# Audio tower on one core: x in rows of six tokens, turned with a stride; attention weights issued by GpSimd; w1's correction later in the order

## The chip, the cores and the metric

One NeuronCore of a Trainium2 chip. The time is the device time of one execution, in microseconds; the profile's span is the part of it that the trace covers. TensorE is PE in the rows, its weight load PEld, VectorE is DVE, ScalarE is ACT, GpSimd is POOL, SyncE is SP.

## The reference

x has 8 sequences of 750 tokens by 64 channels, all float32. Three layers follow one another:

```
h = tanh(tanh(x @ W_in0 + b) @ W_in1 + b)            # mixer, along channels
h = |core| * h * h
h = tanh(tanh(h @ W_out1 + b) @ W_out0 + b)
h = conv(h, 15 taps, stride 2)                       # 750 tokens -> 375
n = layernorm(h); q, k, v = n @ Wq.T, n @ Wk.T, n @ Wv.T
h = h + (relu(causal(q @ k.T)) / max(row, 1)) @ v @ Wo.T
n = layernorm(h); gates = softmax of the top 2 of n @ gate_w + gate_b, of 16 experts
moe = sum over both of gate * (relu(n @ w1[e] + b1[e]) @ w2[e] + b2[e])
h = h + layernorm(n + moe) * gamma + beta
```

## The kernel before

The 8 sequences are taken in four groups g = 0 to 3 of two sequences. Stages carry the names of the plan's steps: `T g.s` is step s of the mixer and convolution of group g, `A g.s` of attention and gating, `E`, `in` and `out` are the experts, `b` their bias, `F` the last layernorm, `H` the residual with beta, `S 0.s` the setup of weights, `W 0.n` is n matmuls on the identity whose result is not used (`keep_warm`; each is two rows of the trace).

The order of each engine is written out by hand in the table `plan` (lines 289 to 331) and `walk` issues it. Engines work strictly in that order; semaphores tie them together. A step that waits holds up all that stands behind it on its engine.

- **T.0** turns x: `x_in[g]` has tokens on 125 partitions and is turned in six transposes on TensorE, each of two tokens by 64 channels, into two PSUM banks (line 919). VectorE (group 0, L713) or ScalarE (groups 1 to 3, L479) copies them to `buf_a`, which then holds the even tokens on the lower 64 partitions and the odd ones on the upper. Group 0 is loaded with six neighbouring tokens on a partition; transpose c of it yields tokens 6p + 2c, so that VectorE puts the columns in order while it copies. Groups 1 to 3 are loaded so that partition p holds tokens of three distant blocks, two at a time (512 bytes a piece), and need no reordering.
- **T.1 to T.3** are three matmul steps (L935 and L944) with ScalarE's tanh (L466 and L473), then a square (T.2: VectorE in group 0, ScalarE L476 in the others). **T.4** is the fourth (L951), with the bias added by VectorE (L734, L727) and tanh on ScalarE (L487, L482). **T.5** is the convolution by matmuls (L962) and the copy `ut` (L491). **T.6** turns its result (L970), copies it (`hres`, L494) and takes moments on VectorE (L641, L644). **T.8** is `xv` (L745).
- **A.1** is the product with `w_qk` (L980, copy L500), **A.2** and **A.3** the logits (L994, masks L762 on VectorE, relu L509 on ScalarE), **A.4** attention times values (L1004, copy L513), **A.5** the product with `w_vo` (L1010) and on VectorE `h` (L768) and its moments, **A.6** a power on GpSimd, **A.7** `xa` (L782), **A.8** and **A.9** the turn and the gate logits, **A.9 to A.11** the top 2 on VectorE, **A.12** the turn of the gates, which SyncE writes to DRAM and reads back broadcast to 64 partitions (`gate_all`, L381).
- **E0.e** (e = 0 to 3) makes the first four experts' inputs without that round trip (L849, L904). `gate g.e` makes the others (L861). `in g.e` is 8 rows at L1064, then ScalarE's relu (L540); `out g.e` is 8 rows at L1078.
- `in 1.2` waits for `cent_F` of group 0 (VectorE's F0.2, L818), because both use one PSUM bank.

Setup: S0.8 turns the bias vectors and scales a weight by |core|, S0.1 turns wo, S0.4 centres wq, wk, wv (L674, L676), S0.2 multiplies them, S0.5 takes the convolution's matrix from `band`, which ScalarE's queue fetches (S0.3, L449). S0.10 to S0.13 subtract `w1_last` (the last row of each expert's w1, broadcast to 63 partitions) from w1 on VectorE (L705), after which SyncE copies w1 to the upper partitions (L394). S0.10 waits until w1 and w1_last are both loaded. The last row goes through DRAM first (`last_row`, L404), and SyncE waits for that (`ld_row`) ahead of `w1_last` (L414).

Of the kernel before, what the change touches and what calls it, by code (L numbers as in the profile page):

```python
# [42 lines left out]
def audio_tower(nc, x, w_in, b_in, w_out, b_out, core, filt, wq, wk, wv, wo,  # L43
                gate_w, gate_b, w1, b1, w2, b2, gamma, beta, out):
    B, T, D = x.shape
# [12 lines left out]
    with ctx:  # L58
# [125 lines left out]
        def conv_banks(g):  # L184
# [111 lines left out]
                in0.14 in0.15 A2.4 out0.14 out0.15 A2.5 in1.0 in1.1 F0.1 out1.0 out1.1 in1.2 in1.3 A2.8 in1.4
                out1.2 A2.9 A3.1 in1.5 in1.6 out1.3 b1.0 in1.7 out1.4 in1.8 out1.5 out1.6 A2.12 in1.9 A3.2 in1.10
                out1.7 A3.3 in1.11 in1.12 out1.8 A3.4 in1.13 out1.9 A3.5 out1.10 in1.14 out1.11 in1.15 out1.12
                out1.13 out1.14 out1.15 in2.0 A3.8 in2.1 F1.1 A3.9 out2.0 in2.2 in2.3 out2.1 in2.4 out2.2 in2.5
                out2.3 b2.0 in2.6 out2.4 A3.12 in2.7 out2.5 in2.8 out2.6 in2.9 out2.7 in2.10 out2.8 in2.11 out2.9  # L300
# [18 lines left out]
                A2.7 gate1.4 gate1.5 F0.3 gate1.6 F0.4 A2.9 gate1.7 A2.10 gate1.8 A2.11 gate1.9 F0.6 gate1.10 H2.0
                A3.2 gate1.11 gate1.12 gate1.13 A3.3 gate1.14 gate1.15 gate2.0 gate2.1 A3.5 gate2.2 gate2.3 A3.7  # L320
                F1.0 gate2.4 H3.0 gate2.5 F1.2 F1.4 A3.9 F1.3 gate2.6 A3.10 gate2.7 A3.11 gate2.8 F1.6 gate2.9
                gate2.10 gate2.11 gate2.12 gate2.13 gate2.14 gate2.15 gate3.0 gate3.1 gate3.2 gate3.3 F2.0 gate3.4
                gate3.5 F2.2 F2.4 F2.3 gate3.6 gate3.7 gate3.8 F2.6 gate3.9 gate3.10 gate3.11 gate3.12 gate3.13
# [791 lines left out]
```

## Time and profile before

| | |
|---|---|
| time, median of 3 runs | 171.78 us (171.33 to 173.0) |
| time of the profiled execution | 171.33 us |
| its span | 169.6 us, so 1.73 us lie around it |
| TensorE busy | 151.3 us (89%) |
| VectorE, ScalarE, GpSimd busy | 102.6, 90.8, 27.5 us |
| DMA | 17.02 MB, mean 100 GB/s |
| mean granted clock of TensorE | 0.98 |

A busy engine is one that has an instruction under way; rows of TensorE overlap, so the increments between starts tell more than the durations. "Idle before" stands in square brackets with what ended it. The page's largest groups are the experts: L1064 with 55.0 us and L1078 with 53.4 us of TensorE.

### The profile page before, as it was taken

How to read it: one execution, taken by the hardware profiler on the slowest of the kernel's cores; microseconds unless marked ns; L12 is line 12 of the kernel's file. 1: busy time of each engine (PE TensorE's matmuls, PEld its weight loads, DVE VectorE, ACT ScalarE, POOL GpSimd, SP SyncE). 2: the span in 40 equal slices, each digit the busy share in tenths (PEclk: the TensorE clock that was granted, in tenths of full speed). 3: DMA queues.
4: the chain of work that ended last, by engine and by line, in shares of the span. 5: the costliest groups of instructions: out<-in, count | busy, mean ns of one | idle time of the engine just before them, and what ended most of it. 6: DMA issues, size and time to landing. Idle time of an engine off the chain costs nothing.

```text
span 169.6 us, 4124 instructions
## 1 busy us (share of the span) xinstructions
PE 151.3 (89%) x1550; PEld 86.9 (51%) x1550; DVE 102.6 (61%) x418; ACT 90.8 (54%) x149; POOL 27.5 (16%) x45
## 2 busy tenths in 40 slices
PE   5996989989899999999969999999999999999600
PEld 5875745559745555344525544545544443577400
DVE  0424262889798787813788965689964367540151
ACT  2261569986665436555445564456566655566310
POOL 7950030030033330000033000030300003000030
PEclk9999999999999999999999999999999999999975
DMA  3164478510017920007893026784023698200002
GB/s 99 43 119 95 126 183 156 122 33 0 4 40 210 252 70 0 4 11 168 240 234 98 6 57 141 220 246 135 4 59 83 206 251 203 47 4 0 0 0 45
DMA packets 16792, 17.02 MB, mean 100 GB/s; under 512 B 8418, under 2 KB 12967, under 8 KB 16709
## 3 DMA queue, kind: packets, MB, share of 16 engines
q1 hardware_dynamic: 15609, 16.22, 37.7%
q0 software_dynamic: 320, 0.09, 1.2%
q10 hardware_dynamic: 844, 0.46, 0.9%
q8 instruction: 12, 0.20, 0.5%
q14 instruction: 7, 0.06, 0.1%
HBM read 15.27 MB, written 0.97 MB: 96 GB/s over the span
## 4 chain that ended last, share of the span: by engine, by line
PE 56%; issue 15%; SPq 10%; DMA 6%; DVE 5%; POOL 2%; ACT 2%; POOLq 1%; DVEq 0%; ACTq 0%
PE z L1064 19%; PE y L1078 19%; DMA w_s<-in_L_ffn_w_dram 6%; SPq L342 5%; PE a L994 3%; PE a L1004 3%; SPq L408 2%; PE z L962 2%; PE a L1025 2%; PE z L1040 2%; PE a L1010 2%; PE a L980 1%; DVE w_s L705 1%; SPq L414 1%; PE y L1086 1%
## 5 line engine op out<-in xcount | busy, mean ns | idle before, releaser
L540 ACT ACTIVATE hid<-z 128x750 f32<-128x750 f32 x64 | 50.2, 796 | 32.9 <-PE z L1064 20.6
L1064 PE MATMUL z<-xg,w_s 64*64 64x375 f32 x512 | 55.0, 482 | 1.9 <-issue 1.2
L1078 PE MATMUL y<-hid,w_s 64*64 64x375 f32 x512 | 53.4, 478 | 0.0
L861 DVE TENSOR_TENSOR xg<-xa_t,gate_all 128x375 f32<-128x375 f32 x60 | 31.6, 545 | 17.4 <-PE z L1064 9.0
L1078 PEld LDWEIGHTS y<-hid,w_s 64*64 64x64 f32 x512 | 22.1, 132 | 16.8 <-issue 11.7
L1064 PEld LDWEIGHTS z<-xg,w_s 64*64 64x64 f32 x512 | 19.3, 132 | 21.4 <-issue 14.5
L592 POOL TENSOR_TENSOR stat_A<-stat_A,minus_half 125x6 f32<-125x6 f32 x4 | 6.2, 1561 | 57.9 <-DVE stat_A L773 57.9
L592 POOL TENSOR_TENSOR stat_F<-stat_F,minus_half 125x6 f32<-125x6 f32 x4 | 5.8, 1439 | 51.1 <-DVE stat_F L651 51.1
L762 DVE SCALAR_TENSOR_TENSOR attn<-a,causal_cap 125x125 f32<-125x125 f32 (+1 forms) x16 | 5.3, 350 | 8.9 <-PE a L994 8.5
L598 POOL TENSOR_TENSOR stat_t<-stat_t,minus_half 125x6 f32<-125x6 f32 x4 | 5.9, 1485 | 27.3 <-DVE stat_t L740 27.3
L874 PE MATMUL a<-ident 128*128 128x128 f32 x44 | 7.9, 333 | 1.6 <-POOL ident L555 1.6
L874 PEld LDWEIGHTS a<-ident 128*128 128x128 f32 x44 | 6.9, 237 | 2.5 <-POOL ident L555 1.6
L814 DVE TENSOR_TENSOR y_t<-y,y_t 128x375 f32<-128x375 f32 x4 | 2.2, 548 | 8.8 <-ACT y_t L529 8.8
L994 PE MATMUL a<-q_t,ut 64*125 64x375 f32 (+2 forms) x48 | 7.2, 405 | 0.0
L509 ACT ACTIVATE attn<-a 125x250 f32<-125x250 f32 (+1 forms) x16 | 5.1, 328 | 3.0 <-PE a L994 1.9
L768 DVE SCALAR_TENSOR_TENSOR h<-a,stat_t,hres 125x64 f32<-125x64 f32 x24 | 5.0, 274 | 1.7 <-PE a L1010 1.7
L1004 PE MATMUL a<-attn,xv 125*64 125x375 f32 (+2 forms) x48 | 6.0, 382 | 0.0
L833 DVE SCALAR_TENSOR_TENSOR y_out<-scaled,stat_F,h 125x64 f32<-125x64 f32 x24 | 5.0, 279 | 1.4 <-POOL stat_F L592 1.4
L994 PEld LDWEIGHTS a<-q_t,ut 64*125 64x125 f32 x48 | 3.9, 182 | 3.6 <-ACT attn L509 1.8
L438 ACT ACTIVATE csq_F<-cent_F 125x384 f32<-125x384 f32 x4 | 2.1, 523 | 6.6 <-DVE cent_F L818 6.6
L1040 PE MATMUL z<-centring,y_t 128*125 128x128 f32 x24 | 3.6, 287 | 2.1 <-DVE y_t L814 1.3
L1004 PEld LDWEIGHTS a<-attn,xv 125*64 125x64 f32 x48 | 3.1, 136 | 4.3 <-issue 2.5
(170 smaller groups left out, 191.7 us busy)
## 6 DMA issues: line engine op xcount, KB each, us to landing
gate_all<-gates_dram SPq DMA_DIRECT2D x54, 187.5 KB, 4.1
x_in<-in_x_dram SPq DMA_DIRECT2D x6, 187.5 KB
gate_all<-gates_dram SPq DMA_DIRECT2D x12, 93.8 KB, 2.8
out_dram<-y_out SPq DMA_DIRECT2D x7, 93.8 KB
w_s<-in_L_ffn_w_dram SPq DMA_DIRECT2D x1, 512.0 KB, 11.5
w_s<-w_s SPq DMA_DIRECT2D x4, 128.0 KB, 2.4
w_last<-last_row SPq DMA_DIRECT2D x1, 504.0 KB
w_s<-in_L_ffn_w_dram SPq DMA_DIRECT2D x1, 504.0 KB
```

The lines of the kernel that those rows point to most:

```text
L342: eng.dma_start(dst, src[p0:p1]).then_inc(x_in_ready[g], 32 // (len(cuts) - 1))
L540: act.activation(hid[:, n % HID], z_pair[e % 2][:, :, 0:TO], ACT.Relu).then_inc(hid_ready.sem, 1)
L592: nc.gpsimd.tensor_tensor(stat[k][:, 2, :], stat[k][:, 1, :], minus_half[:], ALU.pow).then_inc(ln_rstd[k].sem, 1)
L598: nc.gpsimd.tensor_tensor(stat_t[g][:, 2, :], stat_t[g][:, 0, :], minus_half[:], ALU.pow).then_inc(ln_rstd["T"].sem, 1)
L762: nc.vector.scalar_tensor_tensor(out=dst, in0=src, scalar=0.0, in1=cap, op0=ALU.max, op1=ALU.min).then_inc(diag_ready.sem, 1)
L861: nc.vector.tensor_tensor(xg[:, n % XG], xa_t[g % 2][:], gate_all[:, e], ALU.mult).then_inc(xg_ready.sem, 1)
L874: mm(a0[:, 0:P], ident[:], ident[:], start=True, stop=True)
L994: ins = mm((a0, a1)[b][0:TOK, at:at + (NR - m) * TOK], ut[g][f, m * TOK:(m + 1) * TOK], q_t[f, m * TOK:TO], start=True, stop=True)
L1004: ins = mm(a0[b * D:(b + 1) * D, m * TOK:TO], xv1[g][:, PAIR * m + b, :], attn[:, b, at[m]:at[m] + (NR - m) * TOK], start=m == 0, stop=m = ...
L1040: ins = mm(z[0][0][0:TOK, r * P:(r + 1) * P], y_t[:, 1, r * TOK:(r + 1) * TOK], centring[:], start=True, stop=True)
L1064: ins = mm(z[e % 2][b][q, 0:TO], w1_s[f, e, q], xg[f, n % XG], start=True, stop=True)
L1078: ins = mm(y[h][b * D:(b + 1) * D, 0:TO], w2_s[q, e, :], hid[q, (E * g + e) % HID, b], start=e == 0, stop=e == E - 1)
```

## The change

- All groups are loaded with six neighbouring tokens on a partition (1,536 bytes a piece). The transposes write their PSUM columns with a stride of three, so that the tokens come out in order, and VectorE's copy of group 0 is a plain one.
- wq, wk, wv and wo are issued by GpSimd, behind its third fill, in place of SyncE.
- SyncE issues group 1's x ahead of W_out, then groups 2 and 3, and only then `last_row`, b1 and w1; then it waits for the last row and issues `w1_last` and w2.
- The plan is written anew: W0.4, 2, 5, 4, 2 (17 unused matmuls) become W0.3, 3, 1 (7); T1.0 to T1.2 of group 1 stand between steps of group 0; S0.1 and S0.2 stand earlier; on VectorE S0.10 to S0.13 stand behind T1.4 as well; the first expert starts ahead of E0.1; around group 1's first experts VectorE makes four gates ahead of F0.2 and A2.5.

```
 "tensor":
-    T0.0 W0.4 S0.8 T0.1 W0.2 T0.2 W0.5 T0.3 W0.4 T0.4 S0.1 W0.2 T0.5 S0.2 T1.0 T0.6 A0.1 T2.0 T3.0 A0.2
-    T1.1 T2.1 A0.3 T1.2 T3.1 A0.4 T2.2 T1.3 A0.5 T3.2 T2.3 T1.4 T3.3 T2.4 A0.8 T3.4 A0.9 T1.5 T2.5 T3.5
-    A1.1 T1.6 T2.6 T3.6 A0.12 E0.0 E0.1 A1.2 in0.0 E0.2 in0.1 E0.3 A1.3 in0.2 out0.0 out0.1 A1.4 out0.2
+    T0.0 S0.8 W0.3 T0.1 W0.3 T0.2 S0.1 T1.0 S0.2 T0.3 T1.1 W0.1 T0.4 T1.2 T0.5 T2.0 T3.0 T0.6 A0.1 T1.3
+    T2.1 A0.2 T1.4 A0.3 T2.2 T3.1 A0.4 T1.5 A0.5 T3.2 T1.6 T2.3 T3.3 T2.4 T3.4 A0.8 A0.9 A1.1 T2.5 T3.5
+    T2.6 T3.6 A0.12 E0.0 A1.2 in0.0 E0.1 A1.3 E0.2 in0.1 E0.3 A1.4 in0.2 in0.3 A1.5 in0.4 out0.0 out0.1
 ...
-    ... in0.11 out0.10 in0.12 out0.11 A1.12 in0.13 A2.2 out0.12 out0.13 A2.3 in0.14 in0.15 A2.4 out0.14
-    out0.15 A2.5 in1.0 in1.1 F0.1 out1.0 out1.1 in1.2 in1.3 A2.8 in1.4 out1.2
+    ... in0.12 in0.13 A1.12 out0.10 A2.2 in0.14 in0.15 out0.11 out0.12 out0.13 out0.14 A2.3 out0.15 in1.0
+    A2.4 in1.1 F0.1 A2.5 out1.0 in1.2 in1.3 out1.1 in1.4 out1.2 in1.5 out1.3 b1.0 in1.6 A2.8
 "scalar":
-    S0.0 S0.3 T0.1 T0.2 T0.3 T0.4 T0.5 T1.0 T0.6 A0.1 T2.0 T3.0 A0.2 T1.1 T2.1 A0.3 T1.2 T3.1 A0.4 T2.2
+    S0.0 S0.3 T0.1 T0.2 T1.0 T0.3 T1.1 T0.4 T1.2 T0.5 T2.0 T3.0 T0.6 A0.1 T1.3 T2.1 A0.2 A0.3 T1.4 T2.2
+    A0.4 T3.1 T1.5 T3.2 T1.6 T2.3 T3.3
 "vector":
-    T0.0 S0.6 S0.8 T0.2 S0.5 S0.4 T0.4 S0.1 S0.2 S0.14 T0.6 A0.2 T0.8 A0.3 S0.10 S0.11 S0.12 S0.13 A0.5
-    T1.4 A0.7 T2.4 H0.0 T3.4 A0.9 A0.10 A0.11 E0.0 E0.1 T1.6 E0.2 T1.8 E0.3 A1.2 T2.6 A1.3 T2.8 T3.6
-    gate0.4 ... A2.3 gate1.0 gate1.1 gate1.2 F0.0 A2.5 F0.2 gate1.3 A2.7 gate1.4
+    T0.0 S0.6 S0.4 S0.1 S0.8 T0.2 S0.2 S0.5 T0.4 S0.14 T0.6 A0.2 T0.8 T1.4 A0.3 S0.10 S0.11 S0.12 S0.13
+    A0.5 T1.6 A0.7 T1.8 T2.4 H0.0 T3.4 A0.9 A0.10 A0.11 E0.0 T2.6 E0.1 A1.2 E0.2 T2.8 E0.3 A1.3 T3.6
+    gate0.4 ... gate1.0 A2.3 gate1.1 F0.0 gate1.2 gate1.3 gate1.4 gate1.5 F0.2 F0.4 A2.5 gate1.6
 def load_x:
-    if g:
-        src = x[PAIR * g + b].rearrange("(c p s) d -> p c s d", c=NR, s=2)
-        ...
 sync:
     w_tok <- w_in
+    load_x(sp, 1, b)  for b in 0, 1
     w_tok <- w_out
-    last_row <- w1;  load_x(sp, 1, b);  w_in3 <- wq, wk, wv;  wo_s <- wo
     load_x(sp, g, b)  for g in 2, 3
+    last_row <- w1;  w1_s <- b1;  w1_s <- w1
     sp.wait_ge(ld_row, 16)
     w1_last <- last_row
-    w1_s <- b1;  w1_s <- w1
     w2_s <- w2
 gpsimd:
     nc.gpsimd.memset(w_tok[:], 0.0).then_inc(zeroed, 1)
+    w_in3 <- wq, wk, wv;  wo_s <- wo
 vector, T.0 of group 0:
-    dst = buf_a[g][:, halves[h]].rearrange("q (p c) -> q c p", c=NR)
-    src = banks_of(g)[h][:, 0:HT].rearrange("q (c p) -> q c p", p=TOK)
-    nc.vector.tensor_copy(dst, src).then_inc(xt_ready.sem, 1)
+    nc.vector.tensor_copy(buf_a[g][:, halves[h]], banks_of(g)[h][:, 0:HT]).then_inc(xt_ready.sem, 1)
 tensor, T.0:
-    ins = nc.tensor.transpose(banks[b][:, c * TOK:(c + 1) * TOK],
+    ins = nc.tensor.transpose(banks[b][:, c:HT:NR],
                               x_in[g][:, b, 2 * c:2 * c + 2, :].rearrange("p s d -> p (s d)"),
                               ident[0:TOK, 0:TOK])
```

## Rows read from the trace of the kernel before

**Rows 1.** Stretch; busy PE, PEld, DVE, ACT, POOL; granted clock, DMA share, GB/s.

```profile
14.50:24.00 9.50, 6.86 (x53) 5.25 (x52) 4.47 (x25) 4.30 (x8) 0.90 (x1) 1.00 0.46 135
36.00:48.35 12.35, 10.99 (x90) 9.63 (x89) 10.66 (x52) 7.73 (x16) 1.64 (x2) 1.00 0.02 5
48.35:82.00 33.65, 33.65 (x344) 16.23 (x346) 22.31 (x107) 18.03 (x33) 5.57 (x4) 1.00 0.42 105
82.00:90.00 8.00, 6.05 (x65) 2.90 (x61) 7.50 (x30) 3.85 (x6) 1.56 (x1) 1.00 0.91 236
...
164.00:168.00 4.00, 0.00 (x0) 0.00 (x0) 1.26 (x6) 0.00 (x0) 0.87 (x1) 0.50 0.15 31
```

**Rows 2.** Timeline of TensorE: start, length, line, tiles, idle before it.

```profile
15.64 0.24 PE L886 MATMUL a<-ident,wo_s 64*64 64x64 f32 x1 [1.08 <-DMA wo_s<-in_L_attn_Wo_dram]
17.14 1.52 PE L962 MATMUL a<-conv_w,buf_b 125*128 125x122 f32 x12 [0.61 <-ACT buf_b L487]
22.65 0.83 PE L919 MATMUL y<-ident,x_in 125*128 125x125 f32 x6 [0.81 <-DMA x_in<-in_x_dram]
```

**Rows 3.** Timeline of VectorE in the first 20 us.

```profile
5.44 1.29 DVE L713 COPY buf_a<-y 128x375 f32<-128x375 f32 x2 [4.25 <-PE y L919]
...
14.05 0.36 DVE L688 COPY conv_w<-band 125x128 f32<-125x128 f32 x2 [2.83 <-DMA band<-filt_pad]
15.24 0.34 DVE L674 TENSOR_REDUCE w_sum<-w_in 64x3 f32<-64x192 f32 x1 [0.83 <-DMA w_in<-in_L_attn_Wv_dram]
...
15.89 1.01 DVE L734 TENSOR_TENSOR buf_b<-y,bias_last 125x384 f32<-125x384 f32 x2
```

**Rows 4.** Timeline of all engines around w1's correction and the first expert.

```profile
30.13 2.49 DVE L705 TENSOR_TENSOR w_s<-w_s,w_last 63x512 f32<-63x512 f32 x4 [2.59 <-DMA w_s<-in_L_ffn_w_dram]
...
30.77 0.92 PE L1010 MATMUL a<-w_vo,u_t 128*125 128x128 f32 x6
...
32.54 1.23 DVE L768 SCALAR_TENSOR_TENSOR h<-a,stat_t,hres 125x64 f32<-125x64 f32 x6
...
48.35 0.86 PE L1064 MATMUL z<-xg,w_s 64*64 64x375 f32 x8
```

**Rows 5.** Timeline of the stretch from 81 to 87 us.

```profile
81.94 0.55 DVE L861 TENSOR_TENSOR xg<-xa_t,gate_all 128x375 f32<-128x375 f32 x1 [1.12 <-DMA gate_all<-gates_dram]
...
86.12 0.55 DVE L818 TENSOR_TENSOR cent_F<-z,xn 125x384 f32<-125x384 f32 x1
...
86.77 1.49 PE L1064 MATMUL z<-xg,w_s 64*64 64x375 f32 x16 [1.18 <-issue]
```

**Rows 6.** Timeline of the DMA queues (SPq, ACTq, POOLq issue).

```profile
6.00 1.04 SPq L342 DMA_DIRECT2D x_in<-in_x_dram  x2
...
10.69 6.89 SPq L342 DMA_DIRECT2D x_in<-in_x_dram  x4
...
19.83 0.29 SPq L417 DMA_DIRECT2D w_s<-in_L_ffn_w_dram  x1
```

**Rows 7.** Timeline of an issue by GpSimd and of ScalarE's issue of band.

```profile
7.54 0.50 POOL L581 DMA_DIRECT2D gate_s<-in_L_ffn_gate_b_dram  x1
...
7.94 0.36 ACTq L449 DMA_DIRECT2D band<-filt_pad  x1
```

**Rows 8.** Stretches again, columns as in rows 1; DMA share and GB/s are last.

```profile
14.50:20.00 5.50, 3.67 (x33) 3.01 (x32) 2.52 (x10) 1.52 (x4) 0.00 (x0) 1.00 0.35 106
...
22.50:30.00 7.50, 7.35 (x70) 3.76 (x74) 2.35 (x9) 6.19 (x12) 1.36 (x1) 1.00 0.84 160
```

**Rows 9.** Groups by line up to 48.35 us: count, busy, mean ns, idle before.

```profile
L473 ACT ACTIVATE buf_a<-z,vec_cols 128x750 f32<-128x750 f32 x4 | 3.7, 913 | 0.2 <-PE z L944 0.2
...
L641 DVE BATCH_NORM_STATS2 halves_T<-hres 125x6 f32<-125x64 f32 x12 | 1.7, 212 | 1.6 <-ACT hres L494 1.6
...
L919 PE MATMUL z<-ident,x_in 125*128 125x125 f32 x12 | 1.7, 275 | 0.0
...
L644 DVE BATCH_NORM_AGGREGATE mean_var_T<-halves_T 125x2 f32<-125x6 f32 x12 | 1.0, 155 | 0.1
```

More of the change, by code:

```diff
@@ L296, in audio_tower @@
[L296 to L300, printed above, removed]
@@ new lines, in audio_tower @@
+                A2.3 out0.15 in1.0 A2.4 in1.1 F0.1 A2.5 out1.0 in1.2 in1.3 out1.1 in1.4 out1.2 in1.5 out1.3 b1.0
+                in1.6 A2.8 out1.4 in1.7 A3.1 A2.9 out1.5 in1.8 out1.6 in1.9 out1.7 in1.10 out1.8 in1.11 out1.9
+                in1.12 A2.12 out1.10 in1.13 A3.2 out1.11 in1.14 out1.12 out1.13 in1.15 out1.14 A3.3 out1.15 in2.0
+                A3.4 in2.1 F1.1 A3.5 out2.0 in2.2 in2.3 out2.1 out2.2 in2.4 out2.3 in2.5 in2.6 b2.0 A3.8 out2.4
+                in2.7 A3.9 out2.5 in2.8 out2.6 in2.9 out2.7 in2.10 out2.8 in2.11 out2.9 A3.12 out2.10 in2.12
@@ L319, in audio_tower @@
[L319 to L323, printed above, removed]
@@ new lines, in audio_tower @@
+                gate1.5 F0.2 F0.4 A2.5 gate1.6 gate1.7 A2.7 gate1.8 gate1.9 H2.0 gate1.10 F0.3 gate1.11 A2.9 A2.10
+                gate1.12 A2.11 gate1.13 F0.6 gate1.14 gate1.15 A3.2 gate2.0 A3.3 gate2.1 F1.0 gate2.2 gate2.3
+                gate2.4 gate2.5 F1.2 F1.4 A3.5 gate2.6 gate2.7 A3.7 gate2.8 gate2.9 H3.0 gate2.10 F1.3 A3.9
+                gate2.11 A3.10 gate2.12 A3.11 gate2.13 F1.6 gate2.14 gate2.15 gate3.0 gate3.1 F2.0 gate3.2 gate3.3
+                F2.2 gate3.4 F2.4 gate3.5 F2.3 gate3.6 gate3.7 gate3.8 F2.6 gate3.9 gate3.10 gate3.11 gate3.12
@@ L325, in audio_tower @@
+                gate3.13 gate3.14 gate3.15 F3.0 F3.2 F3.4 F3.3 F3.6""",
             "gpsimd": """
@@ L401, in _ @@
             for b in range(PAIR):
+                load_x(sp, 1, b)
+            for b in range(PAIR):
                 sp.dma_start(w_tok[b * D:(b + 1) * D, 2:4, b * D:(b + 1) * D],
                              w_out.rearrange("n d m -> d n m")).then_inc(ld_out, 16)
-            sp.dma_start(last_row[:], w1[:, DX, :]).then_inc(ld_row, 16)
-            for b in range(PAIR):
-                load_x(sp, 1, b)
-            for i, w in enumerate((wq, wk, wv)):
-                sp.dma_start(w_in3[:, i, :], w).then_inc(ld_attn, 16)
-            sp.dma_start(wo_s[:], wo).then_inc(ld_turn, 16)
             for g in (2, 3):
@@ L412, in _ @@
                     load_x(sp, g, b)
+            sp.dma_start(last_row[:], w1[:, DX, :]).then_inc(ld_row, 16)
+            sp.dma_start(w1_s[DX:D].rearrange("h e f -> h (e f)"), b1.rearrange("e f -> (e f)").unsqueeze(0)).then_inc(ld_b1, 16)
+            sp.dma_start(w1_s[0:DX], w1[:, 0:DX, :].rearrange("e h f -> h e f")).then_inc(ld_w1, 16)
             sp.wait_ge(ld_row, 16)
@@ L557, in _ @@
             nc.gpsimd.memset(w_tok[:], 0.0).then_inc(zeroed, 1)
+            for i, w in enumerate((wq, wk, wv)):
+                pool.dma_start(w_in3[:, i, :], w).then_inc(ld_attn, 16)
+            pool.dma_start(wo_s[:], wo).then_inc(ld_turn, 16)
             nc.gpsimd.memset(w_qk[:], 0.0).then_inc(zeroed, 1)
```

35 lines of the change are left out of this document (14 added, 21 removed).

## The prediction

> **What bounds the kernel now.** I read the busy time by stretch first. From 48.35 to 82 us TensorE is busy without a break [rows 1]; there it works through experts, and a change pays only if the experts start sooner or a later gap closes. Two places have gaps. The start: TensorE is busy for 6.86 of the 9.5 us from 14.5 to 24 and for 10.99 of 12.35 from 36 to 48.35, together 4.0 us idle, and some of its busy time there is the unused matmuls. And 82 to 90 us, with 1.95 us idle [rows 1].
>
> The timeline says what the idle time waits for. TensorE stands 1.08 us for wo, and the convolution of group 0 begins only at 17.14 [rows 2], because VectorE's bias of T0.4 stands behind S0.4, which waits for wv: L688 is done at 14.4, L674 runs at 15.24, L734 at 15.89 [rows 3]. The turn of group 3 waits 0.81 us for x [rows 2]. At 27.5 us VectorE runs into w1 and stands 2.59 us; the correction then takes 2.49 us, and `h` of A0.5 starts at 32.54, 0.85 us after L1010 ended at 31.69 [rows 4]. The first expert starts at 48.35 [rows 4].
>
> At 82 to 90 us `in 1.2` waits for `cent_F`, which VectorE makes at 86.12, after the 3.3 us of A2.5; L1064 then starts at 86.77, idle 1.18 us before [rows 5].
>
> **The change, part by part.**
>
> *SyncE's order.* The two loads of group 1 start to be issued at 6.00, those of groups 2 and 3 at 10.69, and the latter hold SyncE for 6.89 us; w1 is issued only at 19.83 [rows 6]. In the new order group 1 stands right behind W_in, at about 3.4 us, groups 2 and 3 behind W_out at 6.2 (four issues at the 0.52 of the first two), w1 at about 9.3. While x alone moves, the rate is flat at 106 GB/s and a share of 0.35 [rows 8]. I use that rate for x in the new form too: 375 KB of group 1 take 3.6 us and land at about 9.3; the 750 KB of the others take 7.2 and land at 16 to 16.5. The last row queues behind them, comes back at about 17.5, and only then is w1_last issued. From 22.5 to 30 us w1_last, w1 and w2 moved at 160 GB/s [rows 8], 1,520 KB in 9.5 us. So w1 and w1_last land between 22 and 26.5. VectorE reaches S0.10 at about 26 in the walk below: the wait of 2.59 us goes, with between 0 and 4 us to spare. Were w1 later than 27.4, every microsecond would count.
>
> The flat rate has a rule behind it. The Trainium skill, DMA: Bandwidth & Descriptors, section "Why a DMA increments its semaphore by 16 and not by 1", says that a DMA uses the largest number of engines up to 16 that divides its outer dimension. For 125 partitions that is 5 of 16, which the share of 0.35 bears out [rows 8]; by the rule longer rows leave x on these five engines, so it speaks against a gain from the wider load itself.
>
> *Attention weights by GpSimd.* An issue takes GpSimd 0.50 [rows 7]; four put off its fills and the later loads by 2 us. Those end before VectorE and TensorE ask for them. The weights leave at 2.0 to 4.2 us and are needed at 8.5 to 10. Both waits, 1.08 [rows 2] and 0.83 [rows 3], go.
>
> *The strided turns.* 24 transposes, 275 ns a row where they follow each other [rows 9]. No row shows TensorE writing PSUM with a stride. Bounds: no cost (VectorE's copy L713, which writes with that stride, takes 0.65 a half [rows 3], near a plain one), and three times the duration, 1.6 us a group and 6.4 in all. I take zero, by the nearest row. The plain copy of group 0 saves some 0.2 us behind other work. Below zero nothing can go, since no column is dropped.
>
> *The plan, walked* with durations of the rows and 0.05 to 0.1 us a hand-over:
> - T0.1 and T0.2 stay where they are (T0.2 at 9.0; W0.3 fills what is won). S0.1 at 9.9, T1.0 at 10.1, S0.2 at 11.0, T0.3 at 11.5: VectorE's square now stands behind S0.1 and S0.8 and starts 0.7 later than now. T1.1 at 12.5, T0.4 at 13.7, T1.2 at 15.1.
> - The bias of T0.4 on VectorE runs at 14.45 instead of 15.89, T0.5 starts at 15.9 instead of 17.14, but ScalarE has T1.1 and T1.2 ahead of the copy of `ut`: it takes tanh at 0.9 each [rows 9] and a square, so `ut` comes at 17.95 (before: 18.70). A0.1 ends at 20.0.
> - Between A0.1 and A0.5 stand T1.3, T1.4, T1.5; A0.4 runs at 26.2 to 27.65, the copy of u waits for ScalarE until 28.45, and VectorE starts `h` of A0.5 at 29.95. Before: 32.54 [rows 4], so 2.6 us are won. VectorE is through with w1's correction at 28.4.
> - Now VectorE sets the pace. T1.6 (six L641 of 212 ns, six L644 of 155 ns overlapping, three small ones: 2.0 us [rows 9]) and T1.8 stand ahead of T2.4, and E0.0 is made at 43.5. E0.0 on TensorE, A1.2, and the first expert starts at 44.8, against 48.35 [rows 4]: 3.55 us. Of it 0.4 is E0.1, which is still owed.
> - Behind that, E0.1 waits for VectorE's T2.6 (0.5) and A1.3 for A1.2 (0.5). So between 2.1 and 3.15 us reach the experts; I take 2.6.
>
> *82 to 90 us.* Gates 1.2 to 1.5 now precede F0.2 and A2.5. F0.2 no longer waits for A2.5, but for `gate_all`: gate 1.2 already waits 1.12 us for its DMA [rows 5]. The next piece lands some 1.7 us later, so gate 1.5 is done at about 82.6 in the new count, cent_F at 83.2; TensorE, which is ready at 81.9, stands 1.3 us there, nearly as long as now. What goes is the second wait, for gates 1.3 and 1.4 behind A2.7. Nothing won (0) to all of the 1.95 us; I take 0.7.
>
> Sum: 2.6 + 0.7 = 3.3 us. The profiled execution took 171.33 us; 168.0 comes out. The median of the three runs is 0.45 above the profiled one, so the forecast for the median is 168.4.
>
> **The rivals.**
>
> *More is won.* E0.1 and A1.3 don't wait, and both gaps from 82 to 90 us close: 3.15 + 1.95 = 5.1, so 166.7 for the median; if ScalarE also has less of a queue than I walked, 166. For it: no row shows these hand-overs in the new order. Against: VectorE has 10.66 of 12.35 us busy before 48.35 [rows 1].
>
> *The wait only moves.* VectorE, now with T1.6 and T1.8 ahead of A0.7 to A0.11, holds back the gates, or `band` comes late and T0.4's bias with it. `band` is issued at 7.94 [rows 7] and lands at 14.05 [rows 3], while group 1's x, issued ahead of it [rows 6], is moving. In the new order groups 2 and 3 go ahead of it or beside it. Each microsecond behind 14.4 costs one on group 0's chain; if it lands at 17, the 2.6 us are gone. The experts then gain 0 to 1: 170.8 to 171.8.
>
> *Slower: the turns.* TensorE takes three times as long for a strided column. T1.0, T2.0 and T3.0 have TensorE waiting on both sides for nothing else, so the 6.4 us are paid almost in full: 168.4 + 6.4 - 0.5 = 174.3. It decides from a turn twice as long (4 times 0.8 = 3.2 us, the whole gain). For it: nothing measured. Against: VectorE's copy above.
>
> *The clock.* Ten unused matmuls go, most of them between 8 and 16 us. The granted clock was 1.00 in every stretch up to 90 us and 0.50 from 164 on, where TensorE did nothing [rows 1]; 1.00 and 0.50 are 2.4 and 1.2 GHz. If it fell for some 4 us near 15 us, where T1.2 to T0.5 wait, TensorE's work there would take 2 to 3 us more: about 171. The Trainium skill, TensorE: Matmul & The Clock Gate, Part 1, says that the gate halves the clock of an engine that was not busy; the trace agrees for the end of the kernel. Against: by the walk, real steps of group 1 stand where the unused matmuls were, and the longest gap is under 1 us.
>
> **The numbers.** Forecast 0.52; more 0.12; the wait moves 0.22; slower turns 0.09; clock 0.05. About 1% (1.7 us) is what a measurement can tell from no change. Below 170.1 lie the first two and a little of the third: faster 0.66. Within 1% lie the rest of the third and most of the clock: 0.24. Slower: 0.10. The range reaches from the rival with more, 166.0, through the moved wait to 172.0; it leaves out the slow turns and the edges of the others. The forecast's own range is 167.4 to 169.6.
>
> **What the profile will show.** Right if: L886 and L674 have no idle time for a DMA before them; L962 starts near 16; L705 starts near 26 without a wait for w1 and `h` of L768 near 30; the first L1064 starts at 44 to 46; L919 stays at 275 ns where turns follow each other; the clock stays at 1.00. Wrong if: L688 waits for `band` beyond 14.5; L919 is at 500 ns or more; L1064 first starts at 47 or later; or TensorE's gaps from 78 to 90 us grow by what the start has won, because `gate_all` is late. The last is the easiest way to miss, since the middle was walked only up to the experts of group 1.

## The result, and the profile after

The changed kernel is slower. It takes 177.83 us (median of 12 runs, 176.42 to 180.05) where the kernel before takes 172.33 beside it; the ratio is 1.031, 95% interval 1.027 to 1.035. The forecast was 168.4, from 166.0 to 172.0. The profiled execution of the changed kernel is the slowest of its twelve, 180.05 us with a span of 178.0; other spans are 174.4 to 177.3.

The issues of loads in the changed kernel (start, length, queue, line, tiles):

```profile
3.44 1.10 SPq L339 DMA_DIRECT2D x_in<-in_x_dram  x2
...
5.89 1.80 SPq L339 DMA_DIRECT2D x_in<-in_x_dram  x4
7.74 2.96 SPq L403 DMA_DIRECT2D last_row<-in_L_ffn_w_dram  x1
...
9.25 0.26 ACTq L440 DMA_DIRECT2D band<-filt_pad  x1
```

All of x is issued before the band. Before, the four attention weights stood between group 1 and groups 2 and 3 on SyncE, so that the band at 7.94 [rows 7] came ahead of the 750 KB issued at 10.69 [rows 6]. What the engines then wait for:

```profile
9.56 0.57 ACT L457 ACTIVATE buf_b<-y,vec_cols 128x376 f32<-128x376 f32 x1 [3.50 <-DMA filt_pad<-filt_row]
...
19.48 0.36 DVE L682 COPY conv_w<-band 125x128 f32<-125x128 f32 x2 [5.90 <-DMA band<-filt_pad]
...
21.14 2.80 PE L954 MATMUL a<-conv_w,buf_b 125*128 125x122 f32 x12 [4.42 <-ACT buf_b L478]
...
51.97 0.86 PE L1056 MATMUL z<-xg,w_s 64*64 64x375 f32 x8
```

The band is copied at 19.48 (before 14.05 [rows 3]). VectorE's bias of T0.4 is queued behind that copy, ScalarE's tanh waits for it, and the convolution starts at 21.14 instead of 17.14 and takes 2.80 us where it took 1.52 [rows 2]. The first expert starts at 51.97, 3.6 us later than before [rows 4]. ScalarE also stands 3.50 us for the filter rows, another small load among those of x, and issues the band only then. The reason for the 2.80 us is in the stretches (columns as in rows 1):

```profile
16.00:20.00 4.00, 0.72 (x8) 0.06 (x5) 0.49 (x3) 0.00 (x0) 0.00 (x0) 0.89 0.39 101
20.00:24.00 4.00, 2.87 (x14) 2.90 (x15) 1.00 (x3) 2.62 (x5) 0.00 (x0) 0.50 0.46 129
24.00:28.00 4.00, 4.00 (x29) 3.15 (x31) 0.44 (x4) 2.77 (x5) 0.00 (x0) 0.75 1.05 179
```

TensorE is busy 0.72 of 4 us before 20, and the granted clock is then 0.50, that is 1.2 GHz, in all of 20 to 24 us, when the convolution and the turns run. It is 0.50 from 19.2 to 26.0. DMA moves 101 GB/s at a share of 0.39 while everybody waits.

The second loss is behind the first expert. From there to the end before took 169.6 - 48.35 = 121.25 us, the changed kernel 178.0 - 51.97 = 126.0. This is the longest of its kind: in the seven kernels below that have the new order of steps behind the start (e2, e3, e5, e7, e8, e10, e14) it takes 122.3 to 125.1, and in the eleven that have the order of before there 121.0 to 121.8. TensorE's longer idle times there, and VectorE's wait for the gates (us in total, times, longest):

```profile
84.73 0.86 PE L1056 MATMUL z<-xg,w_s 64*64 64x375 f32 x8 [1.23 <-DVE xg L853]
...
121.14 1.49 PE L1056 MATMUL z<-xg,w_s 64*64 64x375 f32 x16 [1.40 <-issue]
...
143.83 0.86 PE L1056 MATMUL z<-xg,w_s 64*64 64x375 f32 x8 [0.94 <-DVE xg L853]
145.69 0.86 PE L1056 MATMUL z<-xg,w_s 64*64 64x375 f32 x8 [1.01 <-ACT hid L531]
DVE xg L853 <- DMA gate_all<-gates_dram: 25.7, 14, 6.3
```

In the kernel before, the same wait is 8.2 us.

### The profile page after: what moved, and what is told of

The parts are those of the page before. It is cut to its first block, busy times and chain, and to the rows that moved or that the text cites. A ratio compares the mean times of both kernels' runs of the same rounds, so it can differ in the third digit from the quotient of the medians.

```text
span 178.0 us, 4082 instructions
## 1 busy us (share of the span) xinstructions
PE 151.6 (85%) x1530; PEld 86.3 (48%) x1530; DVE 102.4 (58%) x418; ACT 90.8 (51%) x149; POOL 29.7 (17%) x49
## 4 chain that ended last, share of the span: by engine, by line
PE 31%; DMA 26%; issue 15%; DVE 13%; SPq 5%; ACT 3%; POOL 3%; ACTq 2%; POOLq 1%; DVEq 0%
DMA gate_all<-gates_dram 12%; PE z L1056 7%; DMA gates_dram<-gates_t 6%; DMA band<-filt_pad 6%; PE y L1070 6%; DVE xg L853 4%; DMA filt_pad<-filt_row 3%; SPq L375 2%; SPq L359 2%; POOL stat_A L586 2%; PE z L943 2%; PE a L972 2%; PE a L996 2%; PE a L954 2%; PE z L954 2%
## 5 line engine op out<-in xcount | busy, mean ns | idle before, releaser
L531 ACT ACTIVATE hid<-z 128x750 f32<-128x750 f32 x64 | 50.2, 796 | 35.7 <-PE z L1056 23.2
L1056 PE MATMUL z<-xg,w_s 64*64 64x375 f32 x512 | 53.8, 481 | 5.7 <-DVE xg L853 2.2
L853 DVE TENSOR_TENSOR xg<-xa_t,gate_all 128x375 f32<-128x375 f32 x60 | 31.4, 546 | 29.1 <-DMA gate_all<-gates_dram 25.7
L1056 PEld LDWEIGHTS z<-xg,w_s 64*64 64x64 f32 x512 | 19.2, 132 | 27.8 <-issue 17.5
L1070 PEld LDWEIGHTS y<-hid,w_s 64*64 64x64 f32 x512 | 21.2, 132 | 16.6 <-issue 8.4
L635 DVE BATCH_NORM_STATS2 halves_T<-hres 125x6 f32<-125x64 f32 x24 | 3.4, 212 | 6.7 <-ACT hres L485 6.6
L954 PE MATMUL a<-conv_w,buf_b 125*128 125x70 f32 (+4 forms) x12 | 2.8, 423 | 4.4 <-ACT buf_b L478 4.4
L866 PE MATMUL a<-ident 128*128 128x128 f32 x24 | 4.9, 355 | 1.6 <-POOL ident L546 1.6
L866 PEld LDWEIGHTS a<-ident 128*128 128x128 f32 x24 | 4.0, 248 | 2.5 <-POOL ident L546 1.6
```

What stands on the lines that cost most here:

```text
L531: act.activation(hid[:, n % HID], z_pair[e % 2][:, :, 0:TO], ACT.Relu).then_inc(hid_ready.sem, 1)
L853: nc.vector.tensor_tensor(xg[:, n % XG], xa_t[g % 2][:], gate_all[:, e], ALU.mult).then_inc(xg_ready.sem, 1)
L866: mm(a0[:, 0:P], ident[:], ident[:], start=True, stop=True)
L954: ins = mm(conv_banks(g)[0][:, first[c]:stop[c]], by_tile(buf_b[g])[:, c, :], conv_w[:, c % 2, at:at + stop[c] - first[c]], start=c == 0, ...
L1056: ins = mm(z[e % 2][b][q, 0:TO], w1_s[f, e, q], xg[f, n % XG], start=True, stop=True)
L1070: ins = mm(y[h][b * D:(b + 1) * D, 0:TO], w2_s[q, e, :], hid[q, (E * g + e) % HID, b], start=e == 0, stop=e == E - 1)
```

## The experiments

Eighteen kernels ran. "First expert" is the first row of `z<-xg`, "the rest" the span from there. Medians of different calls differ by some 1 us in the kernel before, so forms are compared by their ratio to it. First expert and the rest are read from one profiled execution each.

### Which part of the change costs

**e1**: the changed kernel with the order of steps (`plan`) of before.

> The changed kernel with the plan of before; x in rows of six, the strided turns, GpSimd's issues and SyncE's new order stay. Theory Q (the loss at the start is SyncE's order: x of groups 1 to 3 goes ahead of ScalarE's filter rows and band): the band still lands at 17 to 20 us, the convolution of group 0 starts at 19 to 21 instead of 17.1, the first expert at 49 to 51; from there on the plan of before keeps its gaps, so 173.5 to 176. Theory P (the new plan is what costs, at the start and behind it): the band may be late but nothing much is lost, 170 to 172.5.

177.09 us, ratio 1.033 (1.025 to 1.040). Convolution at 20.85 with 2.80 us, first expert 53.47, rest 121.5. The start is as bad without the new plan, with the first expert even 1.5 us later; the rest is as short as before.

**e2**: the kernel before with the new `plan` alone.

> The kernel before with the new plan alone; loads, their order and x's layout as before. Q: the band lands at 14 to 15 us; wo and the attention weights come at 15.6, and S0.4 and S0.1 now stand ahead of T0.2 and T0.3 in VectorE's and TensorE's order, so the start loses some 4 to 5 us of its own: the first expert at 51 to 53. P: the waits for gate_all from 80 us on are as in the changed kernel, 20 us or more of VectorE's idle time against 8.2 before; 175 to 179. If the waits for gate_all are no longer than 12 us, P falls for the middle.

178.33 us, ratio 1.039 (1.026 to 1.051). The rest takes 124.1, and VectorE's waits for the gates are 24.4 us. With the old loads the new plan asks for wo and wv too soon:

```profile
15.89 0.31 PE L886 MATMUL a<-ident,wo_s 64*64 64x64 f32 x1 [6.55 <-DMA wo_s<-in_L_attn_Wo_dram]
```

**e3**: the changed kernel with SyncE's order of before; the weights stay on GpSimd.

```
-            for b in range(PAIR):
-                load_x(sp, 1, b)               # was ahead of w_out
+            # w_out, last_row, load_x of group 1, 2, 3, w1_last, b1, w1, w2
```

> The changed kernel with SyncE's old order of loads (W_in, W_out, last row, x of group 1, x of groups 2 and 3, w1_last, b1, w1, w2); attention weights stay with GpSimd, x in rows of six, new plan. Q: the filter rows land by 7.9 us, the band by 14 to 15, the convolution of group 0 starts at 16 to 17.5, the clock stays at 1.00, the first expert starts at 45 to 47.5 and the time falls by 4 to 6 us to 172 to 174. P: the start gains, but what it gains is lost to gate_all from 80 us on: 175 or more.

176.71 us, ratio 1.030 (1.019 to 1.042). The band is in time here: VectorE copies it at 17.79 without a wait. But T1.0 stands 4.45 us for x of group 1, which now comes behind W_out and last_row, and the convolution starts at 21.22 all the same. So either order of SyncE makes a step of the new plan late.

**e4**: the kernel before with rows of six, strided turns and the plain copy, and nothing else.

> The kernel before with only x in rows of six tokens and the strided turns; everything else as before. Q and P alike: the turns keep their 275 ns a row; x of groups 2 and 3 lands 1 us or more sooner and w1 with it, which brings `h` of A0.5 forward by up to 0.85 us: 171 to 172.5, no difference that can be told. A third theory (the strided turns or the longer rows cost by themselves): 174 or more.

170.08 us (10 runs), ratio 0.988 (0.985 to 0.992): this part is a gain of 1.2%.

```profile
9.64 2.92 SPq L339 DMA_DIRECT2D x_in<-in_x_dram  x4
...
15.05 0.36 DVE L682 COPY conv_w<-band 125x128 f32<-125x128 f32 x2 [3.73 <-DMA band<-filt_pad]
...
17.22 1.52 PE L954 MATMUL a<-conv_w,buf_b 125*128 125x122 f32 x12 [0.87 <-ACT buf_b L481]
```

SyncE issues groups 2 and 3 in 2.92 us instead of 6.89 [rows 6], w1 is issued at 15.17, VectorE's wait for it falls from 2.59 [rows 4] to 1.58, and the first expert starts at 46.64. Turns take what they took. The time is firm, its path less so: e5 and e15 have the same start up to this point, and in their profiled executions, the slowest of each, VectorE stands 2.95 and 2.60 us for w1.

**e5**: e4, with the new order of steps behind `in0.8` and `gate0.9`.

> The kernel before with x in rows of six and strided turns, and a plan joined from both: each engine keeps the order of before up to the eighth expert of group 0 and takes the new order behind it. Theory P2 (the new order behind the start costs 2 to 3 us by itself: gates are turned later and the first experts of the next group are asked for earlier, so that gate_all is waited for): first expert at 46.6 as with rows and turns alone, VectorE's waits for gate_all 18 us or more, 172 to 173.5 against 170.1. Rival (gate_all is late in the changed kernel only because of its start): no difference to rows and turns alone, waits of 8 to 10 us, 169.5 to 170.8.

170.93 us, ratio 0.990 (0.985 to 0.994), 0.9 us above e4; the rest takes 122.4. VectorE's waits for the gates are 20.8 us (8.4 in e4, 25.7 in the changed kernel), but TensorE waits only 1.2 us for the product that follows them (0.4 in e4).

**e6**: e4, with the attention weights issued by GpSimd.

```
-            for i, w in enumerate((wq, wk, wv)):
-                sp.dma_start(w_in3[:, i, :], w).then_inc(ld_attn, 16)
-            sp.dma_start(wo_s[:], wo).then_inc(ld_turn, 16)
+            ...                                # the same four on pool, behind the memset of w_tok
```

> The kernel before with rows of six and strided turns, and the attention weights issued by GpSimd; plan and SyncE's order as before. If the wait for wo (0.80 us with rows and turns alone) stands on the path, the first expert starts at 45.5 to 46.3 instead of 46.6 and the time is 169 to 170. Rival (GpSimd's four issues, or x that now goes out ahead of ScalarE's rows of the filter, hold back the band, which VectorE asks for at 11.3 us): the band at 15.5 us or later, 170.5 to 172.

177.72 us, ratio 1.029 (1.026 to 1.033): this one edit costs 7.6 us over e4.

```profile
6.00 3.15 SPq L339 DMA_DIRECT2D x_in<-in_x_dram  x6
...
7.32 0.50 ACTq L440 DMA_DIRECT2D band<-filt_pad  x1
...
19.56 0.36 DVE L682 COPY conv_w<-band 125x128 f32<-125x128 f32 x2 [8.82 <-DMA band<-filt_pad]
...
21.73 2.80 PE L954 MATMUL a<-conv_w,buf_b 125*128 125x122 f32 x12 [6.85 <-ACT buf_b L478]
```

The band is issued 0.5 us earlier than in e4 and comes 4.5 us later; both theories had expected 172 or less. The packets of the trace show how. In both kernels ScalarE's queue moves nothing of `bias_last` and of the band behind it until 10.5 to 11 us, when x of group 1, issued ahead of them, is nearly through (11.4 in e4, 11.1 in e6). In e4 x of groups 2 and 3 starts only at 13.4, and the band moves from 12.1 to 14.5. In e6 it starts at 11.1, and the band, from 13.8 to 19.0, moves between packets of x, which end at 22.2. From 16.5 to 18.0 only 8 packets of ScalarE's queue moved; nothing here shows why.

### Order of issue, and the clock

**e7**: the changed kernel, where SyncE waits for the band (`sp.wait_ge(ld_band, 16)`) before it issues groups 2 and 3.

> The changed kernel, in which SyncE waits for the band to land before it issues x of groups 2 and 3. Q (x in front starves the band): the band lands by 12 to 14.5 us instead of 19.4, T0.4's bias starts by 14.8, the convolution by 16.5, TensorE's gap of 4.4 us and the fall of its clock go, x of groups 2 and 3 lands 2 to 4 us behind the turn of group 2; first expert at 47.5 to 49.5 instead of 52, 172.5 to 175. Rival (the filter's rows, which ScalarE waits for until 9.2 us, are late by themselves and the band with them): the band still beyond 17 us, first expert at 51 or later.

177.53 us, ratio 1.027 (1.021 to 1.032). The bias of T0.4 runs at 15.47, but TensorE now stands 2.14 and 1.70 us for x of groups 2 and 3, the clock is 0.50 from 22 to 26 us, and the first expert starts at 51.88, above both ranges. The wait moved.

**e8**: the changed kernel with 12 unused matmuls (`W0.12`) ahead of T0.5.

> The changed kernel with twelve more unused matmuls on the identity between T1.2 and the convolution of group 0, so that TensorE is busy where it now stands 4.4 us; the band is as late as it was. If the fall of the granted clock to 0.50 is part of the price, the clock stays at 1.00, the convolution takes 1.5 us instead of 2.8 and the turns of groups 2 and 3 with it; the first expert starts 1.5 to 2.5 us earlier, at 49.5 to 50.5, and the time is 175 to 176.3. Rival (ScalarE and VectorE set the pace behind the band, TensorE's slow stretch is covered): first expert at 51.5 to 52, 177 to 178.

173.92 us (10 runs), ratio 1.008 (1.004 to 1.012). The band is as late (19.23), and:

```profile
16.00:20.00 4.00, 3.55 (x32) 2.77 (x27) 0.74 (x3) 0.00 (x0) 0.00 (x0) 1.00 0.34 104
20.00:24.00 4.00, 3.11 (x28) 3.15 (x29) 0.75 (x3) 3.69 (x7) 0.00 (x0) 1.00 0.55 164
24.00:28.00 4.00, 4.00 (x33) 2.03 (x32) 2.49 (x18) 3.63 (x7) 0.98 (x1) 1.00 0.72 139
```

The clock stays at 1.00 and the first expert starts at 49.40 instead of 51.97. Up to there the fall of the clock costs 2.6 of the 3.6 us lost at the start. In all the matmuls give back 177.83 - 173.92 = 3.9 us, more than was expected. The other 1.3 us lie behind the first expert (122.3 us here), where the clock is 1.00 in both kernels up to the last stretch, so that it is not shown that the clock is their cause; see the round trip under "Open".

**e11**: e6 with 20 unused matmuls where 2 stood ahead of T0.5.

> The form with the weights moved to GpSimd on the plan of before, with 20 unused matmuls where 2 stood ahead of T0.5, so that TensorE works while it waits for the band. Theory (late band 3 to 4 us, fallen clock some 4 us more): the band is as late as there (landing at 19 to 20), the convolution starts near 21 with 12 matmuls in 1.5 us, the clock stays at 1.00 up to 90 us, and the kernel takes 173 to 174.5. Rival (the clock only fell in time in which TensorE had nothing to do): 177 as without them.

175.26 us, ratio 1.017 (1.012 to 1.023), above the expected 174.5. The convolution takes 1.52 us at 21.17, but TensorE is idle 1.97 us before it and the clock falls later, to 0.76 in 22 to 24 and 0.50 in 24 to 26 us. The first expert starts at 51.83 instead of 54.41, and the time is 2.5 us shorter than in e6.

**e12**: e4 with the weights still on SyncE, but behind the last load of x. GpSimd does what it did before.

> The form with rows of six and strided turns, the attention weights still issued by SyncE, but behind the last load of x. GpSimd issues what it issued before. Theory (the order in which loads are issued decides): the band lands at 19 or later as in the form with GpSimd, the weights later still (wv and wo at 20 to 22), and the kernel takes 177 to 180. Rival (GpSimd's queue is what delays the band): the band lands by 15.5 and TensorE and VectorE wait for the weights alone, 172 to 175.

179.29 us, ratio 1.041 (1.036 to 1.045).

```profile
7.99 0.80 ACTq L443 DMA_DIRECT2D band<-filt_pad  x1
...
13.65 1.09 SPq L406 DMA_DIRECT2D wo_s<-in_L_attn_Wo_dram  x1
...
19.06 0.36 DVE L682 COPY conv_w<-band 125x128 f32<-125x128 f32 x2 [7.37 <-DMA band<-filt_pad]
...
22.52 0.31 PE L878 MATMUL a<-ident,wo_s 64*64 64x64 f32 x1 [7.48 <-DMA wo_s<-in_L_attn_Wo_dram]
```

The band is late as in e6, so GpSimd is not the cause: it is that the loads of x follow one another without a gap. 16 KB of wo take 8.9 us from issue to use.

**e9**: e6, where SyncE waits for the filter rows and issues the band itself, ahead of all of x.

> Plan of before, rows of six, strided turns, attention weights issued by GpSimd; SyncE waits for the three filter rows, issues the band itself, and only then the six loads of x. Theory (what makes the start late is the place of the band among the issues of DMA, behind x): the band lands at 10 to 13 us, VectorE doesn't stand for it, the bias of T0.4 runs at 14.1 to 14.5, the convolution starts at 15.5 to 16.5 with at most 1 us idle before it, the granted clock stays at 1.00, the first expert starts at 45 to 46.5, and the kernel takes 168.5 to 169.8, a little below the form with the turns alone (170.1). Rival (GpSimd's issues themselves hold something back): the convolution starts at 20 or later as in the form with the weights moved, 175 to 178.

173.07 us (12 runs), ratio 1.002 (0.998 to 1.006): missed. The band is there at 10.96, but `bias_last`, 31 KB that ScalarE issues at 7.67 behind the first load of x, took the band's role:

```profile
15.06 1.02 DVE L723 TENSOR_TENSOR buf_b<-y,bias_last 125x384 f32<-125x384 f32 x2 [3.10 <-DMA bias_last<-in_L_tok_b_out_dram]
```

The convolution starts at 16.32; x is later, with an idle 1.88 us at 22.90 and a clock of 0.62 in 24 to 26.

How the two queues share is plainest here. q1 carries SyncE's loads and q10 ScalarE's (queue, packets, MB, share of 16 engines); first 11.0 to 12.5 us, where x moves without ScalarE's loads, then 13.0 to 14.5, x and `bias_last`:

```profile
q1 hardware_dynamic: 126, 0.19, 33.0%
...
q1 hardware_dynamic: 99, 0.14, 25.6%
q10 hardware_dynamic: 99, 0.03, 7.4%
```

One packet of `bias_last` (256 bytes) moves for each packet of x (1,536 bytes), and together they take the 33.0% that x took alone.

**e10**: the changed kernel with the loads of e9, the band issued by SyncE ahead of x.

> The changed kernel with the same order of loads: SyncE waits for the filter rows and issues the band ahead of x. Theory: the band lands at 10 to 13, x of group 1 at 11 to 12 (T1.0 waits up to 1.5 us for it), the convolution starts at 16 to 17, the clock stays at 1.00, the first expert starts at 45 to 47, and the kernel takes 170 to 172: what the new order costs behind the first expert (some 1 to 3 us) eats what the start wins. Rival (the prediction's walk was right but for the band): 168 to 169. Rival (the new order is itself the loss): 175 or more.

177.74 us, ratio 1.027 (1.021 to 1.034): missed. T1.0, which the new plan has early, stands 3.69 us for x until 14.96. So each of the orders tried with loads of 125 rows (the changed kernel, e2, e3, e7, e10) makes some step of the new plan wait.

**e13**: e9, with `bias_last` issued by SyncE ahead of the band.

> The form in which SyncE issues the band ahead of x, with bias_last issued there too, behind the last row of w1. In that form the bias of T0.4 had stood 3.10 us for bias_last, which ScalarE had issued behind two loads of x. Theory (whatever is issued behind x lands late, whatever its size): that wait goes, the bias of T0.4 runs at 13.8 to 14.5, the convolution starts at 15.2 to 16.2, and x of groups 2 and 3 is a little later than there (23 us) and holds TensorE for 2 us or more with a fall of the clock at 24 to 26; 169.5 to 173. Rival (bias_last was late by its own broadcast from DRAM): it lands at 15 again, and nothing changes.

172.63 us (10 runs), ratio 1.003 (0.999 to 1.008). The bias runs at 13.61 without a wait for a DMA, so `bias_last` had been late by its place. The gain is then lost to x: TensorE idles 2.24 us for it at 22.43.

### The five engines

**e14**: the changed kernel, with x of groups 1 to 3 and the band in two pieces each. Each queue keeps its order of issue.

```
-                load_x(sp, 1, b)
+                load_x(sp, 1, b, (0, 112, TOK))     # groups 2, 3 and the band likewise
```

> The changed kernel with x of groups 1 to 3 and the band loaded in two pieces each, of 112 and 13 rows, where 125 rows went in one; order of issue as in the changed kernel. Theory with engines (125 rows keep 5 of 16 engines busy, a share of 0.35 and 106 GB/s; 112 rows can use all 16): x moves at 200 GB/s or more, the share goes above 0.6 in 8 to 16 us, the band lands at 12 to 14 although it stands behind x, the convolution starts by 17.5, the clock stays at 1.00, 168 to 171. Theory without (memory or the order alone sets the rate): the band lands at 18 or later as in the changed kernel, 176 to 178.

171.20 us (10 runs), ratio 0.994 (0.989 to 0.999). x moves much faster:

```profile
8.00:10.00 2.00, 2.00 (x26) 1.27 (x25) 0.22 (x1) 1.65 (x4) 2.00 (x5) 1.00 0.71 184
10.00:12.00 2.00, 0.86 (x18) 0.55 (x16) 1.35 (x5) 0.79 (x1) 2.00 (x5) 1.00 0.86 254
...
12.70 0.36 DVE L685 COPY conv_w<-band 125x128 f32<-125x128 f32 x2
...
15.72 1.55 PE L957 MATMUL a<-conv_w,buf_b 125*128 125x122 f32 x12
...
44.30 0.86 PE L1059 MATMUL z<-xg,w_s 64*64 64x375 f32 x8
```

The last column was 106 at a share of 0.35 [rows 8], and 126 at 0.34 in the changed kernel where x in rows of six moved alone (19 to 20 us); it is now up to 254 at 0.86. The band no longer holds VectorE, no engine waits long, the clock stays at 1.00 and the first expert starts at 44.30. But this is not the width alone, for the order between the queues has changed with it:

```profile
6.72 0.80 ACTq L442 DMA_DIRECT2D band<-filt_pad  x2
...
7.30 3.52 SPq L340 DMA_DIRECT2D x_in<-in_x_dram  x8
```

The filter rows come sooner and SyncE has twice the issues, so that the band is issued ahead of groups 2 and 3. No run has pieces of x with the band behind all of them. The width by itself is in e13 and e16. The rest takes 168.9 - 44.30 = 124.6 us.

The Trainium skill, DMA: Bandwidth & Descriptors, section "Why a DMA increments its semaphore by 16 and not by 1", says which engines a DMA of SyncE or ScalarE takes: the lowest-numbered k. By that rule x, the band and `bias_last`, all of 125 rows, stand on the same five engines, and a load of 112 rows has 16. The shares of 0.35 and 0.86 agree with the number, and the counts of e9 agree with the same five: x and `bias_last` together take the share that x took alone, 33.0%.

**e15**: e4 with x in such pieces.

> The form with rows of six and strided turns alone (170.1, the fastest so far), with x of groups 1 to 3 in pieces of 112 and 13 rows. Theory with engines: x lands 2 to 4 us earlier, w1 behind it as well, so that the wait of VectorE for w1 (1.58 us) shrinks to under 0.5, while SyncE issues six DMAs more; 168.5 to 170. Theory without: 170 to 171, the wait for w1 stays.

168.25 us (6 runs), ratio 0.976 (0.971 to 0.981); the profiled execution is the slowest, 169.48. The time was met, but not by the way expected: the wait for w1 did not shrink (2.60 us). The band came at 12.71 and VectorE's bias at 14.74 (15.98 in e4), but the first expert starts at 46.62 as in e4, so the profiled execution doesn't show where the gain of the others lies.

**e16**: e13 with x and the band in such pieces, on the plan of before.

> Plan of before, weights by GpSimd, band and bias_last issued by SyncE ahead of x, and x and the band in pieces of 112 and 13 rows. Theory with engines: neither the band, nor bias_last, nor x of groups 1 to 3 holds anything back, the convolution starts at 15.2 to 16.2, the clock stays at 1.00, the first expert starts at 44.5 to 46, 167 to 169: faster than every form so far. Theory without: x of groups 2 and 3 lands at 23 again, 170 to 173.

167.69 us (6 runs, 167.00 to 168.37), ratio 0.972 (0.967 to 0.977). First expert 44.88, rest 121.0; no engine waits for x or the band. Against e13, whose order of issue it has, the pieces give 3.1% (1.003 to 0.972): x of groups 2 and 3 is through at 15.6 instead of 22.0, and TensorE's 2.24 us are gone. With e15, e17 and e18 it is the fastest form, 2.3 to 2.8% below the kernel before; the four can't be told apart.

### The rest

**e17**: e14, with the order of steps of before behind `in0.8` and `gate0.9`.

> The changed kernel with x and the band in pieces of 112 and 13 rows (171.2 us; first expert at 44.30, 124.6 us from there to the end), and behind in0.8 and gate0.9 the order of steps of before (there 121.25 us from the first expert to the end). Theory (the new order behind the start loses some 3 us to waits for the gates of groups 2 and 3): the first expert starts at 44.3 again, 121 to 122 us follow, and the kernel takes 167.5 to 169. Rival (the rest is longer because of what the new start leaves owed, E0.1 and the steps of group 1): 124 us follow again, 170.5 to 171.5.

168.81 us (6 runs), ratio 0.975 (0.969 to 0.980). First expert 44.07, rest 165.6 - 44.07 = 121.5. Four stretches at the same distance from the first expert, first e14:

```profile
74.30:84.30 10.00, 8.00 (x81) 3.93 (x81) 6.63 (x18) 4.41 (x9) 0.00 (x0) 1.00 0.87 219
104.30:114.30 10.00, 9.23 (x100) 5.05 (x100) 7.15 (x21) 5.39 (x10) 0.00 (x0) 1.00 0.79 198
124.30:134.30 10.00, 9.12 (x109) 3.65 (x101) 3.62 (x14) 5.50 (x8) 0.00 (x0) 1.00 0.21 56
134.30:144.30 10.00, 8.22 (x94) 3.80 (x96) 6.84 (x17) 5.11 (x8) 1.56 (x1) 1.00 0.90 248
```

then e17:

```profile
74.07:84.07 10.00, 8.43 (x88) 4.18 (x84) 6.75 (x28) 3.94 (x8) 1.56 (x1) 1.00 0.88 236
104.07:114.07 10.00, 10.00 (x119) 5.33 (x115) 9.07 (x38) 5.52 (x9) 1.56 (x1) 1.00 0.87 221
124.07:134.07 10.00, 9.66 (x125) 4.50 (x117) 4.19 (x9) 6.11 (x9) 0.00 (x0) 1.00 0.61 171
134.07:144.07 10.00, 9.66 (x113) 4.97 (x114) 6.67 (x19) 5.74 (x8) 1.32 (x1) 1.00 0.67 165
```

TensorE is busy 34.57 of 40 us in one and 37.75 in the other, a difference of 3.2; the rest differs by 3.1. So the new order behind the start costs 3.1 us here (by the ratios 1.9%, 3.3 us). The gates of groups 2 and 3 are ready 54.6 and 82.5 us after the first expert in e14 and 50.2 and 75.7 in e17: A2.3 and what follows stand behind two more `in` steps and one more `out` step in the new order.

**e18**: the order of steps of e17 on the loads of e16.

> The same order of steps on the loads of the fastest form so far (167.7 us; band and bias_last by SyncE ahead of x, first expert at 44.88). If the new order of the start is worth what the prediction gave it (2 to 3 us), the first expert starts at 43 to 44 and the kernel takes 166.5 to 167.5; if it only needs x earlier and has nothing else to give, T1.0 waits for x of group 1 and the first expert starts at 44.5 to 45.5, 167.5 to 169.

169.17 us (6 runs), ratio 0.977 (0.972 to 0.983), first expert 45.30. The new start has no value of its own over e16 (44.88); with x behind band and bias it has nothing more to give.

## Why the prediction was wrong

- **The strided turns cost nothing: right.** In the changed kernel at full clock six of them take 0.86 us, as before; with rows of six they are the part that gains (e4).
- **SyncE's order: group 1's landing was right, that of groups 2 and 3 and the effect on others were not.** x of group 1 was through at 8.9 us (predicted 9.3), x of groups 2 and 3 at 21.1, not at 16 to 16.5. They started only at 10.8, and then shared with the band, `bias_last` and w1; the sum had x move alone. The rate of 106 was of pieces of 512 bytes: alone, rows of six moved at 126 to 127 GB/s (e6, 9 to 11 us) at the same share, so the wider load was a gain. The prediction read the rule of the five engines as speaking only against a gain, and did not ask who else stands on them.
- **"Attention weights by GpSimd cost nothing": the step that failed first.** The waits for wo and wv went as predicted, but the four issues on SyncE from 7.08 to 10.65 (6.9 to 9.6 in e4) had held x of groups 2 and 3 back while the band moved. Taken out, they cost 7.6 us (e6), and it is their place and not GpSimd (e12). In the changed kernel this and SyncE's order act together: with the old order alone the band is in time, and x of group 1 is late (e3).
- **The band "lands as before", 14.05: wrong.** It came at 19.48. The rival "the wait only moves" named it, and its rule of one microsecond each behind 14.4 gives 5 us, not the 2.6 it stopped at; it had stopped at a landing at 17. By the prediction's own sum x was through only at 16 to 16.5, so that 17 was no upper end for a load behind x or among it.
- **The clock: the right mechanism and price, held apart.** It was put at 2 to 3 us and 0.05, as a case of its own. By the first expert it cost 2.6 (e8; 3.9 over the whole kernel), and it follows from the late band: whoever waits there makes TensorE idle. The late band and the clock belonged in one sum.
- **The first expert at 44.8: right for other loads.** It started at 51.97, 7.2 us later: the 5 of the band and the 2.6 of the clock cover that. With x and band in pieces the same plan starts it at 44.30 (e14).
- **w1: gone, but by luck.** VectorE's wait of 2.59 us is gone in the changed kernel, which comes to w1's correction at 32.63, 6.6 us later than walked. In e14 it comes there at 24.94 and does not wait either.
- **82 to 90 us, +0.7, and nothing behind it: wrong.** The sum allowed 121.5 us for the rest; the new order took 124.6 (e14). The prediction walked it up to the gates of group 1 only and called this the easiest way to miss.

In sum, by the ratios to before: the changed kernel is at 1.031. The same loads in pieces, with the order between the queues that came of it, bring it to 0.994, 6.4 us; the matmuls that keep the clock had given back 3.9 (e8). The old rest brings it to 0.975, 3.3 us; and there it takes 168.8, where the forecast was 168.4. These steps were made one on the other, and the effects need not add up in another order: behind the old start the new rest costs only 0.9 (e5).

**Open.** How the new rest can cost 0.9 in e5 and 3.1 in e14. A part is the round trip of group 1's gates through DRAM, from the issue of the write to the first read: 2.33 us in e5 and 4.26 in e14, at a DMA share of 0.00 to 0.16, so hardly by traffic. TensorE's 1.45 us of idle time at 76.46 in e14 follows from it. The rest goes with this round trip in all eight kernels that have the new order behind the start: 2.3 us and a rest of 122.3 and 122.4 (e8, e5); 3.8 us and 124.1 and 124.0 (e2, e7); 4.1 to 4.3 us and 124.3, 124.6 and 126.0 (e3, e14, the changed kernel). e10 has 3.4 us and 125.1; there and in the changed kernel the trip of group 0 is long too (4.4 and 4.1). In the twelve with the old order group 1's trip is 2.3 to 2.6 us. So about 1 us is the order's own price and some 2 more come with a long trip. Nothing here shows what makes it longer, or whether it differs from one execution of a kernel to the next.

## What to carry to other kernels

Before a DMA is moved, list every load that is issued behind the place it goes to and behind the place it leaves, on both hardware queues: an issue that does no harm may be what lets a small, urgent load go first. Look also at the share of the DMA engines that a load takes while it moves alone: here loads of 125 rows took a third and held each other up, and cut into 112 + 13 rows they moved at up to 254 GB/s and gave 3.1% with the order unchanged (e13 to e16). And price a late input on TensorE's path with the clock that falls while it waits.
